# Folding W on GpSimd beside the K and Q projections, and a re-ordered end, in an eight-core sandwich transformer layer

### What does this kernel compute?

```python
# x: (8, 2048, 1024) float32, C = D = 1024, NH = 16 heads of 64
x = x + layernorm(attention(layernorm(x)))        # Wq, Wk, Wv, Wo; rotary q and k
x = x + layernorm(ffn(layernorm(x)))
# attention, per head:
att = softmax(rope(q) @ rope(k).T * 64 ** -0.5)   # 2048 x 2048
out = (att @ v) @ Wo.T
# ffn(x):
y = real(ifft(einsum('bnd,do->bno', fft(x), w_freq_real + 1j * w_freq_imag))) + bias
```

### Which lines change?

Three things. (1) The fold of W moves from VectorE to GpSimd, ahead of the first `q_half`; its loads move from SyncE's to ScalarE's queue and are paced by the rotary embeddings that are done. The tables and staging buffers move to addresses that are free then. M's matmuls start at step 4 instead of 12, at 20/13 instead of 5/3 units a step. (2) The last head is divided in four pieces of 128 queries; each tile's projection first takes the heads that are ready. The last ffn tile of the group before is done in 6 steps instead of 12. (3) In the end, layernorm 3 takes its sum from the residual's accumulator and its squares from a pass of ScalarE; `bn_stats` of layernorm 4 starts on a half.

```diff
-    M_START = 12
+    M_START = 4
     def units_by(i):
-        return max(0, min(FIRST[-1], 5 * (i - M_START + 1) // 3))
+        return max(0, min(FIRST[-1], 20 * (i - M_START + 1) // 13))
...
 @blk.gpsimd
+        e.wait_ge(t_vp, NT)
+        wload(W0[:], wq_h, d_wq)
+        edge_fold(0)
+        edge_fold(1)
+        for b in range(8):
+            fold(b)                     # the body of fold is that of VectorE before
...
+        def last_mean3(tc):
+            e.wait_ge(v_x1, n + tc + 1)
+            e.tensor_scalar(sl3(ngm3, tc), sl3(sum3, tc), -1.0 / D, None, ALU.mult).then_inc(g_ngm3, 1)
+        def last_scale3(tc):
+            e.wait_ge(a_sq, tc + 1)
+            e.tensor_scalar(sl3(sq3, tc), sl3(sq3, tc), 1.0 / D, EPS, ALU.mult, ALU.add).then_inc(g_rs3, 1)
+            e.tensor_tensor(sl3(rs3, tc), sl3(sq3, tc), mhalf[:], ALU.pow).then_inc(g_rs3, 1)
+            e.tensor_tensor(sl3(nr3, tc), sl3(ngm3, tc), sl3(rs3, tc), ALU.mult).then_inc(g_nr3, 1)
+        ln_scale(ln_of(2, n)); last_mean3(0)
+        ln_scale(ln_of(2, n + 1)); last_scale3(0); last_mean3(1)
+        ln_scale(ln_of(2, n + 2)); last_scale3(1); last_mean3(2)
+        ln_scale(ln_of(2, n + 3)); last_scale3(2); last_mean3(3); last_scale3(3)
...
 @blk.tensor
-                for m in range(18 * u // 12, 18 * (u + 1) // 12):
+                per = 12 if n < TCQ * LASTQ - 1 else 6
+                for m in range(18 * min(u, per) // per, 18 * min(u + 1, per) // per):
                     ffn_part(n, m)
+        def last_oproj(tc, ms):
+            n, ps = TCQ * LASTQ + tc, ps_tail(LASTQ, tc)
+            for m in ms:
+                ng, kc = m // NC, m % NC
+                if m == 0:
+                    e.wait_ge(v_ot, NH * NQG - 1)
...
+                if kc == NC - 1:
+                    e.wait_ge(v_chunk, tc + 1)
+                if tc == 2 and m == NC:
+                    e.wait_ge(v_chunk, TCQ)
...
+            if i == NI - 1:
+                last_oproj(0, range(0, 5))
             values(i)
             behind(i)
-        for i in range(NI, NI + 8):
-            behind(i)
+        last_oproj(0, (5, 6, 8, 9, 10, 11, 12, 13, 14, 7, 15))
+        for tc in range(1, TCQ):
+            last_oproj(tc, range(16))
...
 @blk.vector
-        edge_fold(0)
-        fold(0)
-        edge_fold(1)
-        fold(1)
...
+        def normalize_last(tc):
+            hc, c = NH * NQG - 1, 128 * tc
+            pv = pv_of(hc)
+            e.reciprocal(rec[64:128, c:c + 128], pv[0:64, c:c + 128]).then_inc(v_rc, 1)
+            e.tensor_tensor(OT[LASTQ % 2][64:128, QG * (NH // 2 - 1) + c:QG * (NH // 2 - 1) + c + 128],
+                            pv[64:128, c:c + 128], rec[64:128, c:c + 128], ALU.mult).then_inc(v_chunk, 1)
...
-                    if h < 3:
-                        fold(2 * h + 2); fold(2 * h + 3)
...
             e.scalar_tensor_tensor(x1l(n + tc), ps_tail(LASTQ, tc), sl1(rstd, m), xr_of(n + tc),
-                                   ALU.mult, ALU.add).then_inc(v_x1, 1)
-            e.wait_ge(v_x1, n + tc + 1)
-            ln_stats(ln_of(3, n + tc), x1l(n + tc))
+                                   ALU.mult, ALU.add, accum_out=sl3(sum3, tc)).then_inc(v_x1, 1)
...
-        last_stats2(0); last_stats2(1)
-        last_residual(0)
-        last_stats2(2)
-        last_residual(1)
-        last_stats2(3)
-        last_residual(2); last_residual(3)
+        normalize_last(0); normalize_last(1)
+        last_stats2(0)
+        normalize_last(2)
+        last_residual(0)
+        last_stats2(1)
+        normalize_last(3)
+        last_residual(1)
+        last_stats2(2); last_residual(2); last_stats2(3); last_residual(3)
...
 @blk.scalar
+        for b in range(8):
+            e.wait_ge(g_fold, 4 if b < 2 else 4 + 2 * (b - 1))
+            e.wait_ge(v_rope, 3 * b + 2)
+            e.dma_start(out=Wm[b % 2], in_=wm_h[b % 2][:, 2048 * (b // 2):2048 * (b // 2) + 2048]).then_inc(d_wm[b % 2], 16)
...
             e.wait_ge(t_sc, i + 1)
+            if i == 0:
+                e.wait_ge(g_fold, 20)
...
         for tc in range(TCQ):
+            e.wait_ge(g_ngm3, tc + 1)
+            e.activation(squares, x1l(n + tc), AF.Square, bias=sl3(ngm3, tc),
+                         accum_out=sl3(sq3, tc)).then_inc(a_sq, 1)
+            e.wait_ge(g_nr3, tc + 1)
```

More of the change, by code:

```diff
@@ L105, in build @@
     csum = sb("csum", [128, NSL], F32)
+    sum3, ngm3, sq3 = sb("sum3", [128, TCQ], F32), sb("ngm3", [128, TCQ], F32), sb("sq3", [128, TCQ], F32)
+    rs3, nr3 = sb("rs3", [128, TCQ], F32), sb("nr3", [128, TCQ], F32)
     ccol = sb("ccol", [128, 16], F32)
@@ L115, in build @@
     d_tab, d_ones = S("d_tab"), S("d_ones")
-    d_p0t, d_wedge = S("d_p0t"), [S("d_wedge0"), S("d_wedge1")]
+    d_p0t, d_st, d_wedge = S("d_p0t"), S("d_st"), [S("d_wedge0"), S("d_wedge1")]
     d_wm = [S("d_wm0"), S("d_wm1")]
@@ L131, in build @@
     t_sc, t_pv, t_op, t_ff = S("t_sc"), S("t_pv"), S("t_op"), S("t_ff")
-    v_half, v_fold, v_pq = S("v_half"), S("v_fold"), S("v_pq")
+    t_half = S("t_half")
+    v_pq = S("v_pq")
     v_st, v_mv = S("v_st"), S("v_mv")
-    v_hT = S("v_hT")
+    v_hT, v_chunk = S("v_hT"), S("v_chunk")
     v_rs, v_rope = S("v_rs"), S("v_rope")
@@ L140, in build @@
     a_h, a_vev, a_exp = S("a_h"), S("a_vev"), S("a_exp")
-    a_h2, a_y4 = S("a_h2"), S("a_y4")
+    a_sq, a_h2, a_y4 = S("a_sq"), S("a_h2"), S("a_y4")
+    g_half, g_fold = S("g_half"), S("g_fold")
     g_m, g_const, g_qz = S("g_m"), S("g_const"), S("g_qz")
     g_var, g_rstd, g_nmr, g_h2, g_out = S("g_var"), S("g_rstd"), S("g_nmr"), S("g_h2"), S("g_out")
-    g_c4 = S("g_c4")
+    g_c4, g_ngm3, g_rs3, g_nr3 = S("g_c4"), S("g_ngm3"), S("g_rs3"), S("g_nr3")
     hs, rop = hr[:, 0:4096], hr[:, 4096:8192]
     early = x1g[:].bitcast(BF16)
-    rsc, cosb, sinb = early[:, 0:1024], early[:, 1024:1536], early[:, 1536:2560]
+    cosb, sinb = early[:, 0:512], early[:, 512:1536]
+    rsc = rec[:].bitcast(BF16)
     qz, biasb, onesb = hr[:, 0:2048], hr[0:1, 2048:3072], hr[0:1, 3072:3200]
     h2s, h2T = hr[:, 4096:6144], hr[:, 6144:8192]
-    Wm = [xs[:, 0:2048], x1g[:, 0:2048]]
-    tabC, tabS = hr[:, 4096:8192], W0[:, 4096:8192]
+    Wm = [xs[:, 0:2048], xs[:, 2048:4096]]
+    tabC, tabS = early[:, 1536:6144], W0[:, 4096:8192]
     Ct, Crow = tabC[:, 0:2052], tabC[0:1, 2056:2569]
@@ L162, in build @@
     X_v = [W1[:, 2048 * i:2048 * i + 2048] for i in range(4)]
-    Fd_v = [tabC[:, 3200:3204], tabC[:, 3204:3208]]
-    Fo = [tabS[0:1, 2048:2561], tabS[0:1, 2564:3076]]
-    X_c = {0: tabC[:, 3208:3212], 3: tabC[:, 3212:3216]}
+    Fo = [tabC[0:1, 3096:3609], tabC[0:1, 3612:4124]]
+    Fd_v = [tabC[:, 4128:4132], tabC[:, 4132:4136]]
+    X_c = {0: tabC[:, 4136:4140], 3: tabC[:, 4140:4144]}
     X1e, X2e = tabS[0:1, 3080:3593], tabC[0:1, 2576:3088]
[L167 to L171, removed]
+    Wd = [hr[:, 3200:3232].bitcast(F32), hr[:, 3232:3264].bitcast(F32)]
+    Wo1 = xs[0:1, 0:2052]
+    q_set = [hr[:, 4096:8192].bitcast(F32), xs[:, 0:2048]]
+    quarter = lambda nb, k: q_set[nb % 2][:, 512 * k:512 * k + 512] if k < 4 else x1g[:, 0:512]
     edge_q = [quarter(0, 0)[0:1], quarter(0, 1)[0:1]]
@@ L206, in build @@
     xr_of = lambda n: slot(xs, n, 2) if n < N14 else slot(xs, n, NB)
+    squares = U1[:, 2048:3072]
+    sl3 = lambda t, tc: t[:, tc:tc + 1]
     y4_of = lambda tc: late[:, 4096 + 1024 * tc:5120 + 1024 * tc]
@@ L216, in ln_of @@
         else:
-            k = {2: (0, 1, 3, 5), 3: (2, 4, 6, 7), 4: (8, 9, 10, 11)}[which][tc]
+            k = {2: (0, 1, 2, 3), 4: (4, 5, 6, 7)}[which][tc]
         return NT + 12 * qg + k
@@ L240, in _ @@
             to_rT(g, U1, g)
-            if g == 0:
-                e.wait_ge(a_h, NT)
-                e.dma_start(out=Wm[0], in_=wm_h[0][:, 0:2048]).then_inc(d_wm[0], 16)
         def xload2(n):
@@ L250, in _ @@
         for g in range(NT):
+            if g == NT - 1:
+                e.wait_ge(t_qp, NT)
+                e.dma_start(out=St, in_=st_h[:]).then_inc(d_st, 16)
             to_rT(NT + g, U0, g)
[L253 to L268, removed]
         e.wait_ge(g_m, 16)
@@ L335, in _, with edge_fold, fold @@
                 e.dma_start(out=sinb[:], in_=sinT_h[:]).then_inc(d_tab, 16)
-        e.wait_ge(t_vp, NT)
-        wload(W0[:], wq_h, d_wq)
+        def edge_fold(w):
+            op = (ALU.add, ALU.subtract)[w]
+            e.wait_ge(d_wedge[w], (48, 16)[w])
+            if w == 0:
+                e.tensor_tensor(Wd[0][:, 0:8], Wd[0][:, 0:8], Wd[0][:, 8:16], ALU.add)
+                e.tensor_tensor(Wd[1][:, 0:8], Wd[1][:, 0:8], Wd[1][:, 8:16], ALU.subtract)
+            e.tensor_tensor(Wo1[:, 0:1026], Wo1[:, 0:1026], Wo1[:, 1026:2052], op).then_inc(g_half, 1)
+            e.wait_ge(g_half, w + 1)
+            if w == 0:
+                e.tensor_tensor(Fd_v[0], Wd[0][:, 0:4], Wd[0][:, 4:8], ALU.add).then_inc(g_fold, 1)
+                e.tensor_tensor(Fd_v[1], Wd[1][:, 0:4], Wd[1][:, 4:8], ALU.add).then_inc(g_fold, 1)
```

(146 more changed lines are left out.)

### What does the profiler show before the change?

The page is one execution under the profiler, slowest core; times in us unless marked ns, Lnnn a source line. Parts: engine busy times, 40 slices in busy tenths (PEclk is TensorE's granted clock), DMA queues, the critical chain, the costliest instruction groups (busy, mean ns, idle before and its releaser), DMA issues.

```text
span 862.8 us, 12646 instructions; the slowest of 8 cores (857.5 to 862.8 us)
## 1 busy us (share of the span) xinstructions
PE 807.8 (94%) x3737; PEld 345.1 (40%) x3737; DVE 536.9 (62%) x512; ACT 576.8 (67%) x594; POOL 209.2 (24%) x339
## 2 busy tenths in 40 slices
PE   0999999997599999999999999999999999999885
PEld 0454444442244344334443444444444444444331
DVE  3353699885683346456666665766666576566674
ACT  2344000006399699898888988989888898888412
POOL 3242100100000022612222332223422224221343
PEclk9999999999699999999999999999999999999988
DMA  9593954443630000160201020110210011211033
GB/s 204 139 192 72 161 108 80 79 74 88 213 128 1 1 1 2 49 98 11 64 25 38 25 62 25 37 38 25 58 41 25 26 38 41 36 47 38 24 109 111
DMA packets 65093, 56.84 MB, mean 66 GB/s; under 512 B 52227, under 2 KB 54404, under 8 KB 64004
## 3 DMA queue, kind: packets, MB, share of 16 engines
q1 hardware_dynamic: 59478, 47.26, 20.6%
q0 software_dynamic: 5552, 8.78, 7.0%
HBM read 43.85 MB, written 8.39 MB: 61 GB/s over the span
## 4 chain that ended last, share of the span: by engine, by line
PE 90%; DMA 5%; DVE 2%; issue 1%; ACT 1%; POOL 0%; SPq 0%; DVEq 0%; POOLq 0%; ACTq 0%
PE psA L613 27%; PE psB L632 25%; PE psB L544 10%; PE psA L544 8%; PE psB L685 5%; PE psB L657 5%; PE psB L456 4%; DMA W<-wvt 3%; PE psA L685 1%; PE psA L657 1%; PE psB L689 1%; DMA x1g<-wim 1%; PE psB L458 1%; PE psA L561 1%; DVE rec L832 0%
## 5 line engine op out<-in xcount | busy, mean ns | idle before, releaser
L976 ACT ACTIVATE xs<-psA 128x1024 bf16<-128x1024 f32 x512 | 515.9, 1025 | 188.1 <-PE psA L613 176.2
L832 DVE RECIPROCAL rec<-psB 64x512 f32<-64x512 f32 x64 | 214.7, 3355 | 155.2 <-PE psB L632 154.4
L613 PE MATMUL psA<-hr,U 128*128 128x512 bf16 x1024 | 306.3, 381 | 2.0 <-ACT xs L976 1.0
L632 PE MATMUL psB<-xs,U 128*128 128x512 bf16 x1024 | 306.0, 380 | 0.0
L632 PEld LDWEIGHTS psB<-xs,U 128*128 128x128 bf16 x1024 | 100.0, 98 | 122.4 <-issue 3.0
L613 PEld LDWEIGHTS psA<-hr,U 128*128 128x128 bf16 x1024 | 89.7, 97 | 139.7 <-issue 57.1
L544 PE MATMUL psB<-W,U 128*128 128x512 bf16 x432 | 97.6, 382 | 0.7 <-DMA W<-wvt 0.7
L324 POOL TENSOR_SCALAR vv<-mv 128x1 f32<-128x1 f32 x64 | 16.7, 261 | 333.3 <-DVE mv L736 333.0
L347 POOL COPY hr<-U 64x512 bf16<-64x512 bf16 x64 | 39.4, 616 | 215.2 <-PE psA L613 136.0
L544 PE MATMUL psA<-W,U 128*128 128x512 bf16 x336 | 74.8, 379 | 0.0
L657 PE MATMUL psB<-W 128*128 128x512 bf16 x224 | 72.0, 379 | 0.1
(11 more groups left out here) (129 smaller groups left out, 542.2 us busy)
## 6 DMA issues: line engine op xcount, KB each, us to landing
xs<-x SPq DMA_DIRECT2D x32, 512.0 KB, 4.4
out<-x1g SPq DMA_DIRECT2D x15, 512.0 KB, 2.7
xs<-wrm SPq DMA_DIRECT2D x4, 1024.0 KB, 7.8
x1g<-wim SPq DMA_DIRECT2D x4, 1024.0 KB, 6.3
W<-wvt POOLq DMA_DIRECT2D x2, 1024.0 KB, 24.3
W<-wkpt POOLq DMA_DIRECT2D x1, 2048.0 KB, 26.7
W<-wqpt POOLq DMA_DIRECT2D x1, 2048.0 KB, 18.2
W<-wot POOLq DMA_DIRECT2D x1, 2048.0 KB, 17.0
```

Of the source, the lines that this page charges most:

```text
L613: ins = e.matmul(ps[:, 512 * k:512 * k + 512], U1[:, T * (h // 2) + 128 * kt:T * (h // 2) + 128 * kt + 128], qz[:, QG * (hc % NB):QG * (hc ...
L632: ins = e.matmul(pv, U2[:, o:o + 128], PT[:, 1024 * (i % NB) + 512 * k:1024 * (i % NB) + 512 * k + 512], start=(kt == 0), stop=(kt == NT - 1))
L832: e.reciprocal(rec[o:o + 64, :], pv[l:l + 64, :]).then_inc(v_rc, 1)
L976: e.activation(slot(PT, i, NB), pss_of(i), AF.Exp, scale=0.125).then_inc(a_exp, 1)
```

### What were the times without the change?

| what | value |
| --- | --- |
| time, median of 3 runs | 864.82 us (864.8 to 865.49) |
| the profiled execution: time, span of its slowest core | 864.39 us, 862.8 us |
| spans of the eight cores | 857.5 to 862.8 us |
| busy: TensorE / ScalarE / VectorE / GpSimd | 94% / 67% / 62% / 24% |
| chain that ended last | TensorE 90%, DMA 5%, VectorE 2% |

### What did the forecast say?

TensorE was taken to bound nearly the whole span, so gains come only where it stands or runs at half clock. 865 - 16 - 1 - 7 + 1 + 2 = 844, called 843 us as the end might give more; range 837 to 849.

### Faster or slower?

The edit saved 1.2% of the run time.

The changed kernel takes 854.82 us against 865.01 us, a ratio of 0.9876 with a 95% interval of 0.9853 to 0.9898: faster by 10 us, where 22 were forecast. The profiled execution took 856.05 us; the span of its slowest core is 854.5 us, and the spans run from 844.3 to 854.5 us, wider apart than before (857.5 to 862.8).

What follows compares the result with a forecast made beforehand.

Steps and rivals of the forecast that it cites:

- The cost of GpSimd beside VectorE: While K and Q are made: GpSimd's fold and 8 MB of loads may stretch VectorE's operations, taken as 2 us lost.
- The standstill of 13.4 us and the half clock behind it: Step 12 of attention: TensorE stands during W's loads and fold, then runs at half clock; folding earlier saves 16 us.
- The earlier start of M: Attention from step 4: M's matmuls spread over steps that ScalarE bounds, about 1 us gained.
- The last ffn tile of the group before in 6 steps: Before the end: squeezing this ffn tile into 6 steps costs 1 us.
- The end: From the last division to the ffn: divided in quarters, projection waiting less, layernorm 2 starts 6 to 7 us earlier; counted 7.
- The strongest way to no gain: K and Q stage: GpSimd's traffic grows VectorE's work by a third, 26 us more, kernel about 867 us; slower given 0.04.

### Why was the prediction wrong?

The forecast was 843 us; measured were 854.82. The direction was right, and 10 of 22 us came. The main cause of the gap is one term: what GpSimd's work costs VectorE while K and Q are made. With GpSimd's fold cut into shorter operations and nothing else changed, the kernel took 846.38 us, inside the range of 837 to 849 that was forecast.

**The cost of GpSimd beside VectorE, taken as 2 us: the step that failed.** The prediction saw that VectorE has 7% of slack there and asked by how much its operations would be stretched. They are not stretched, they are stopped. An add of two SBUF tensors that comes due while a GpSimd operation runs ends 0.55 us after that one, however long it still had to run (81 of the 86 that met one on the eight cores; the other five met its last 0.1 us): one due at 153.74 us, 0.43 us into a GpSimd operation of 2.34 us, took 2.46 instead of 0.69 us. About 10 of the 32 adds of each core met one, and their sum rose from 22.2 to 33.3 us (medians over the cores). The last rotary add came 10.1 us later, TensorE stood 5.6 us in K and Q on the slowest core and 4.4 us more at the start of attention, and then ran at half clock for a while.

With the same fold cut into four times as many GpSimd operations the kernel took 846.38 us, although GpSimd worked longer. That is 8.4 us less than the changed kernel by the medians, 6.7 by the ratios to the kernel before, and at the exponential behind which M is done the median core was 10.6 us ahead. That is the number behind the main cause. What is left of the cost there is not in it: the adds still take 4.3 us more than 22.2. With the fold nearly left out it took 846.36 us; with the 8 MB of loads nearly left out 856.79, so the loads are no part of it. With one operand of the add in PSUM no add waited at all; that kernel took 864.57 us, because VectorE then needs 3.99 us a tile where TensorE needs 3.46.

The Trainium skill has this rule: "SBUF — State Buffer", section "Who interferes with whom", says that a VectorE instruction with two SBUF inputs contends with a GpSimd instruction that reads SBUF, that one with at most one SBUF input doesn't (outside the two-port modes), and that the port pair they share is an exclusive lock. The traces agree in all three: 0.69 to 2.46 us for the add, 1225 and 1215 ns unchanged for the products that read PSUM, and all 32 adds at 1.23 us with an operand in PSUM.

**The standstill of 13.4 us and the half clock behind it, 16 us: right.** With W folded in time, TensorE was to lose nothing at step 12 of attention. With the fold in pieces the median core starts exponential 113, by which M is done, at 341.2 us instead of 357.4, that is 16.2 us sooner, the earlier start of M included and the rest of the contention taken off; the forecast's terms for the same stretch give 15 (16 and 1, less 2). In the changed kernel 5.6 of the 16.2 us were left.

**The earlier start of M, 1 us: not isolated.** From exponential 20 to 113 the median core needed 124.9 us before and 121.3 after, 3.6 us less. By the two schedules 26 units of M instead of 15 are done by step 20, so fewer are left for this stretch; what they cost in steps 4 to 20, and what the fold's absence from VectorE gives, no run separates.

**The last ffn tile of the group before in 6 steps, 1 us: 1.9.** From exponential 504 to the end of the last one, number 511, it takes 10.7 instead of 8.8 us.

**The end, 7 us: 5.3 on the median core, and about 3 at a like clock.** Behind the last exponential it is 49.2 instead of 54.5 us. The forecast began at the division of the last head. From there on it was right: layernorm 2 of the first tile begins 2.8 instead of 9.9 us after the division, 7.1 us sooner, where 6 to 7 were forecast. But it took for granted that the division would start as early as before; it starts 4.4 us after the last exponential's end instead of 1.1, behind the previous tile's layernorm. So the ffn's first matmul comes 21.4 instead of 25.4 us after it, 4 us sooner.

With the new end alone, and the fold as before, the kernel took 862.45 us, 1.5 less than before, where the forecast's own terms (7 less 1) give 6. There the part behind the last exponential took 48.4 us on the one core whose clock stayed at 1.00 until its last matmul, and 51.4 to 51.6 on the five where it fell to half twice, as it did on all eight cores of the kernel before (54.4 to 55.3 us). So some 3 us of the end go with the clock, and only a core that keeps it comes near the 7 us (54.5 less 48.4 is 6.1); what makes one core keep it and another not was not isolated. Dividing and scaling in another order moved the division 2.2 us forward and the time not at all (846.21 against 846.38 us): the round of each tile over three engines became longer and the last tile later. Which order would give the full 7 us stays open.

**The strongest way to no gain** (VectorE's work a third longer through GpSimd's traffic) named the right stage and pair of engines. It was priced as a stretch of all operations, where the cost lies in one kind of operation and in the length of what it meets.

### What carries over to other kernels?

Before work goes to GpSimd beside a busy VectorE, sort VectorE's operations: here the adds of two tensors from SBUF each paid for the rest of the GpSimd operation that they met, and the operations with an operand in PSUM paid nothing. Price it as meetings times remaining length, not as a percentage, and if such operations can't be avoided, cut GpSimd's into short ones: here four times as many gave back 8.4 us by the medians (6.7 by the ratios) although their sum grew by a third. And where a stage has 7% of slack, the price of moved work falls nearly whole on the path: 11.1 us more of adds made the last one 10.1 us later. Where an end is re-ordered, look first at when its first operation can start, and not only at what follows it.

### What was not expected of the hardware?

- A GpSimd operation on one partition holds VectorE up like one on 128: 1x1026 took 1.99 us, and an add that met one took up to 2.3 us.
- Of the 86 adds that met a GpSimd operation on the eight cores, 81 ended 0.55 us after it, with waits from 0.1 to 2.2 us; the other five met its last 0.1 us.
- Between two GpSimd operations without a wait in between, a waiting VectorE operation gets its turn: beside a run of eight GpSimd operations of 0.5 us an add took 0.82 us.
- The same end took 48.3 to 48.4, 49.1 to 50.0 or 51.4 to 51.6 us on different cores, with none, one or two stretches at a granted clock of 0.5 (1.2 GHz) before the last matmul; this held for all 24 cores of the three kernels with this end and layernorm order that were compared.
